# An attention kernel at the start of a batch: the mask's first piece, the normalisation and the last weighted sum change places

### What does this kernel compute?

```python
scores = jnp.einsum('bhtd,bhsd->bhts', q, k) / scale
scores = jnp.where(mask, scores, -jnp.inf)
attn = jax.nn.softmax(scores, axis=-1)
out = jnp.einsum('bhts,bhsd->bhtd', attn, v)
...
x = x + jnp.tanh(g_xattn[0]) * _L0_xattn_ref(_layernorm(x, axis=-1), ctx_1024, mask_BxS2_bf1, ...)
x = x + jnp.tanh(g_ffn[0]) * _L0_ffn_ref(_layernorm(x, axis=-1), ...)
```

### What does the change do?

The diff has three parts. The mask's first piece for batch b+2 is made by ScalarE after the exponentials of the last chunk of batch b, instead of in chunk 0 of batch b+1; its second piece moves from chunk 3 to chunk 0, and the keys' second piece from chunk 1 to chunk 2. Of the four turns of maxima in the chunks 1 and 2, one moves to the end of chunk 0, one stays in the weighted sum of chunk 1, and two stand after the scores of chunk 2; a group's first batch keeps the slots it had. VectorE normalises at the end of chunk 1, ahead of the maxima of chunk 2, and TensorE's last weighted sum of the batch before follows the one before it with no turn between.

```diff
--- before.py
+++ after.py
@@ -56,11 +56,12 @@
 
 
 
-SEG_SLOTS = [(), (2, 3), (0, 2), (2, 3), (0, 3), (0, 2), (0, 2, 3), (0, 2), (0, 2), (0, 2, 3), (0,), ()]
+SEG_SLOTS_FIRST = [(), (2, 3), (0, 2)]
+SEG_SLOTS = [(3,), (2,), (2, 3), (2, 3), (0, 3), (0, 2), (0, 2, 3), (0, 2), (0, 2), (0, 2, 3), (0,), ()]
 MAX_SLOT, ROW_SLOTS = (11, 3), ((0, 1), (0, 1))
 
-KEY_STEPS = {(0, 0): ("ct", 0), (0, 2): ("mask", 0), (1, 2): ("ct", 1), (3, 2): ("mask", 1), (4, 2): ("ct", 2),
-             (5, 2): ("mask", 2), (6, 2): ("c", 0)}
+KEY_STEPS = {(0, 0): ("ct", 0), (0, 2): ("mask", 1), (2, 2): ("ct", 1), (4, 2): ("ct", 2), (5, 2): ("mask", 2),
+             (6, 2): ("c", 0)}
 EARLY = [("ct", 0), ("mask", 0), ("ct", 1)]
 POOL_CT, POOL_C = 5, 7
 O_HI, O_LO = 4, 3
@@ -85,7 +86,7 @@
         for j, (k, slot) in enumerate(ROW_SLOTS):
             plan[k][slot].append(("row", j))
     for k in range(NC):
-        for slot in SEG_SLOTS[k] if has_next else ():
+        for slot in (SEG_SLOTS if has_last else SEG_SLOTS_FIRST + SEG_SLOTS[3:])[k] if has_next else ():
             plan[k][slot].append(("seg", n))
             n += 1
     assert n == (N_SEG if has_next else 0)
@@ -569,6 +570,8 @@
                     if not (first and k == 0):
                         exponentials(b, k, first, lambda: next_keys(k, 1))
                     next_keys(k, 2)
+                    if k == NC - 1 and i + 2 < GB:
+                        masks(b + 2, u, 0)
 
             def load_next(g):
                 act.dma_start(x_next[0:TT, :, :], x[bass.ds(g * GT, GT), :].rearrange("(t p) n -> p t n", p=TT)
@@ -812,10 +815,10 @@
                             for j in range(len(ROW_SLOTS) if k == 0 and not first else 0):
                                 turn += 1
                                 row(u, j, base + turn, a_banks[(turn - 1) % 2])
-                            if k == LAG - 1 and not first:
-                                normalise(b - 1)
                             if not (first and k == 0):
                                 add_shift(b, k, u, base + len(ROW_SLOTS))
+                        if slot == 3 and k == LAG - 2 and not first:
+                            normalise(b - 1)
                         for kind, j in plan[k][slot]:
                             if kind != "row":
                                 turn += 1
@@ -1075,8 +1078,6 @@
                         take(kind, j, g, i, u, v, base, before[0])
 
                 for k in range(NC):
-                    if k == LAG - 1 and not first:
-                        weighted(b - 1, NC - 1, 1 - u, False, lambda: None)
                     if not (first and k == 0):
                         scores(b, k, u, v, first, lambda: fill(k, 0))
                     if first and k == 1:
@@ -1086,6 +1087,8 @@
                         weighted(b, k - LAG, u, first, lambda: fill(k, 2))
                     elif k < LAG - 1 and not first:
                         weighted(b - 1, NC - LAG + k, 1 - u, False, lambda: fill(k, 2))
+                        if k == LAG - 2:
+                            weighted(b - 1, NC - 1, 1 - u, False, lambda: None)
                     else:
                         fill(k, 2)
                     fill(k, 3)
```

### What does the profiler show before the change?

How to read it: one execution, slowest core, us unless ns; L and a number is a source line. 1 busy time by engine, 2 the same in 40 slices (tenths; PEclk the granted TensorE clock), 3 DMA queues, 4 the chain that set the end, 5 groups by cost and what they waited for, 6 DMA issues and landing times.

```text
span 1595.4 us, 35933 instructions
## 1 busy us (share of the span) xinstructions
PE 1507.5 (94%) x15036; PEld 1122.0 (70%) x15036; DVE 1207.7 (76%) x2664; ACT 988.8 (62%) x1409; POOL 972.9 (61%) x490
## 2 busy tenths in 40 slices
PE   6799999999999999999999999999999999999978
PEld 5277777775667777786567777778556777777645
DVE  5688888845788888873788888884578888887255
ACT  5677777765157777874317777776514777777321
POOL 0588888861038888893007888887102888888400
PEclk9799999999999999999999999999999999999979
DMA  9122222211002222131002222221100222220000
GB/s 325 62 56 63 62 76 60 70 32 44 1 25 76 63 74 58 56 68 52 5 1 68 56 63 62 74 61 35 56 1 24 57 76 61 72 61 18 8 0 13
DMA packets 85186, 87.45 MB, mean 55 GB/s; under 512 B 58656, under 2 KB 76288, under 8 KB 85024
## 3 DMA queue, kind: packets, MB, share of 16 engines
q1 hardware_dynamic: 79456, 79.65, 18.1%
q10 hardware_dynamic: 5568, 5.51, 1.2%
HBM read 70.46 MB, written 1.84 MB: 45 GB/s over the span
## 4 chain that ended last, share of the span: by engine, by line
PE 82%; DVE 10%; ACT 3%; issue 2%; DMA 1%; POOL 0%; POOLq 0%; DVEq 0%; SPq 0%
PE o_ps L1058 26%; PE sc_ps L1036 24%; PE sc_ps L959 15%; PE a_ps L1010 7%; PE a_ps L959 5%; DVE sc_ps L790 2%; ACT p_f L530 2%; DVE xn L733 2%; DVE o_f L772 1%; PE o_ps L1010 1%; PE a_ps L1014 1%; DMA p_f<-in_x 1%; PE sc_ps L974 1%; DVE stats L695 1%; DVE xn L708 1%
## 5 line engine op out<-in xcount | busy, mean ns | idle before, releaser
L428 POOL TENSOR_TENSOR p_hl<-p_f,p_hl 125x896 f16<-125x896 f32 x384 | 718.9, 1893 | 428.9 <-ACT p_f L530 428.8
L1058 PEld LDWEIGHTS o_ps<-keys,p_hl 125*128 125x128 f16 x9216 | 531.0, 98 | 88.0 <-POOL p_hl L428 20.9
L1058 PE MATMUL o_ps<-keys,p_hl 125*128 125x129 f16 (+3 forms) x9216 | 561.9, 213 | 10.9 <-POOL p_hl L428 10.9
L1036 PE MATMUL sc_ps<-q_all,keys 128*125 128x448 f16 x2304 | 542.9, 356 | 18.6 <-ACT p_f L530 18.5
L790 DVE SCALAR_TENSOR_TENSOR sc_ps<-sc_ps,mask_c,shift_b 125x896 f32<-125x896 f32 x384 | 444.4, 1157 | 90.6 <-PE sc_ps L1036 75.2
L525 ACT ACTIVATE p_hl<-sc_ps 125x896 f16<-125x896 f32 x384 | 352.2, 917 | 245.7 <-DVE sc_ps L790 245.7
L733 DVE CUSTOM_DVE_ANT_0 xn<-a_ps,mask_b 128x500 f32<-128x500 f32 x609 | 392.5, 674 | 63.1 <-PE a_ps L1010 37.6
L1036 PEld LDWEIGHTS sc_ps<-q_all,keys 128*125 128x125 f16 x2304 | 296.7, 137 | 129.1 <-ACT p_f L530 30.5
L530 ACT ACTIVATE p_f<-sc_ps 125x896 f32<-125x896 f32 x384 | 350.9, 914 | 0.0
L1010 PE MATMUL a_ps<-keys,q_all 128*128 128x500 f16 x609 | 230.7, 380 | 7.3 <-DVE maxes L733 3.1
L634 ACT ACTIVATE p_f<-sc_ps 128x448 f32<-128x448 f32 x56 | 30.4, 543 | 202.0 <-PE sc_ps L959 202.0
(11 more groups left out here) (141 smaller groups left out, 1289.8 us busy)
## 6 DMA issues: line engine op xcount, KB each, us to landing
ct_f<-in_ctxT SPq DMA_DIRECT2D x32, 750.0 KB, 4.3
c_f<-in_ctx SPq DMA_DIRECT2D x32, 750.0 KB
mask_u<-in_maskT SPq DMA_DIRECT2D x32, 187.5 KB
q_all<-in_wqT SPq DMA_DIRECT2D x2, 1024.0 KB, 10.0
keys<-in_wo SPq DMA_DIRECT2D x2, 1024.0 KB, 10.9
p_f<-in_x ACTq DMA_DIRECT2D x4, 448.0 KB, 3.6
xg<-in_x ACTq DMA_DIRECT2D x4, 448.0 KB, 3.8
out<-xg ACTq DMA_DIRECT2D x4, 448.0 KB, 3.2
```

Source lines behind the costliest of these rows:

```text
L428: nc.gpsimd.tensor_tensor(p_hl[0:SP, k % NPB, 1, :], p_f[0:SP, k % 2, :], p_hl[0:SP, k % NPB, 0, :], ALU.subtract).then_inc(p_ready, 1)
L1036: mm = nc.tensor.matmul(sc_ps[k % 2][0:SP, a, 0:HALF], ct[u][kp][:, keys_k], q_all[:, b % GB, qp, a * HALF:(a + 1) * HALF], start=n_pass = ...
L1058: mm = nc.tensor.matmul(o_ps[:, bank, at:at + c1 - c0], p[:, q], cv[u][0:SP, k, c + c0:c + c1], start=k == 0 and t in (0, 3) and n == 0, s ...
```

### How fast was the old version?

| what | before |
|---|---|
| median of three runs | 1597.13 us (1595.94 to 1597.79) |
| profiled execution: its own time, its span | 1597.08 us, 1595.4 us |
| TensorE (PE) busy | 1507.5 us, 94% |
| VectorE (DVE) busy | 1207.7 us, 76% |
| ScalarE (ACT) busy | 988.8 us, 62% |
| GpSimd (POOL) busy | 972.9 us, 61% |
| shares of the chain that ended last | PE 82%, DVE 10%, ACT 3% |
| a maximum on VectorE (L733) | 674 ns mean |
| one mask piece, one keys' piece on ScalarE (L499, L482) | 0.62 us each |

### Did it help?

The edit saved 0.73% of the run time.

| what | before | after |
|---|---|---|
| median | 1597.07 us (1595.94 to 1597.79, 4 runs) | 1584.98 us (1584.15 to 1586.09, 4 runs) |
| ratio | 1 | 0.9927, 95% interval 0.9914 to 0.9941 |
| span of the profiled execution | 1595.4 us | 1583.0 us |

The change is worth 12.1 us, 0.73%. It was forecast at 1588.5 us, 8.6 us less than before.

The account below looks back on a forecast made before the run. TensorE was taken to bound the kernel, except early in a batch, where VectorE does. A gain of 0.5 less 0.13 us, times 24, is about 9 us off 1597.1; predicted 1588.5 us, between 1581 and 1595.5.

Parts of the forecast that it names:

- VectorE bounds the start of a batch: From 285 to 295 us, early in a batch, VectorE, busy 4.96 of 5 us in the second stretch, sets the pace.
- The wait for the mask is what is taken away: At 24 batch starts VectorE waits about 1.0 us for the mask's first piece; making it a batch earlier removes that.
- The normalisation and the shift of chunk 2 start 1.2 us sooner: Normalisation, at 288.38 us, and chunk 2's shift, at 289.54, can start some 1.2 us sooner; last weighted sum ends about 287.13.
- Two maxima instead of one ahead of the next shift give back 0.67 us: On VectorE, two maxima then precede the next shift, giving back 0.67 us; about 0.5 us of gain is left.
- The keys' piece behind the mask's piece costs 0.13 us: At a batch's end ScalarE makes the mask piece first; the keys' first piece comes later, costing TensorE about 0.13 us.
- The sum: Per batch start 0.5 - 0.13 = 0.37 us; times 24 about 9 us; 1597.1 - 9 is about 1588.
- The last batch of a group gains nothing: A group's last batch has no maxima, so the prediction gave it no gain.
- The feared other side: Keys' piece 0.62 us late at chunk 0, TensorE idles 0.6 us 24 times: about 1602.6 us; chance of slower 0.08.

### Why was the prediction right, and which of its steps were off?

The prediction said faster by 8.6 us, and the kernel got faster by 12.1 us (1597.07 to 1584.98 us, ratio 0.9927 with the interval 0.9914 to 0.9941).

The main cause: at the start of a batch VectorE sets the pace, from the end of the last weighted sum of the batch before to the maximum that frees a bank for a product of TensorE in chunk 4. The change takes other maxima out of the way of the normalisation, so that the normalisation and the shift of chunk 2 start 1.08 us sooner, and one maximum more behind that shift gives back 0.61 us. The bank came 12.95 us after the batch's opening transpose before and 12.48 us after, TensorE runs without a pause behind it, and the period fell by as much, from 34.74 to 34.27 us. 24 batches have this start; 24 x 0.475 us is 11.4 us.

- *VectorE bounds the start of a batch.* Right: in six of seven kernels, with parts of the change put in or left out, the period moved with that bank to within 0.02 us. The prediction left out that in the kernel before ScalarE stood nearly as close: chunk 4's scores waited 0.59 us for its exponential of chunk 2, and by an estimate from the spacing of such products in the trace (0.38 us) the bank alone cost only 0.10 us more. Both follow VectorE's shift of chunk 2, so one move freed both.
- *The wait for the mask is what is taken away.* This step was wrong as a cause by itself. With the mask's pieces moved alone the wait of 1.0 us was gone and the kernel took 1599.05 us, against 1595.91 us for the kernel before run beside it: VectorE waited 1.15 us for the product inside the scores of chunk 2 instead, and the normalisation stayed at 8.34 us. With all but the mask's move it took 1615.71 us, with a wait of 2.30 us. So the mask early is a condition for the rest and worth nothing alone. The prediction named this wait but did not put its 1.0 us into the sum, so the sum did not suffer.
- *The normalisation and the shift of chunk 2 start 1.2 us sooner.* They start 1.08 us sooner (8.34 to 7.26 us, 9.50 to 8.42 us). The difference is the stall at the keys' piece, which the prediction took off separately: with that stall away the normalisation started at 7.09 us, 1.25 us sooner, the distance that the prediction had read as 288.38 - 287.13 and rounded.
- *Two maxima instead of one ahead of the next shift give back 0.67 us.* Mis-sized. The two starts 286.29 and 286.88 us show that a maximum costs 0.59 us when the next instruction follows at once: its end overlaps the next one's beginning. 0.67 us is its duration, not its pace. From the shift of chunk 2 to that of chunk 3 the gain went from 1.08 to 0.47 us, 0.61 us less.
- *The keys' piece behind the mask's piece costs 0.13 us.* Nearly right: with the mask's piece behind the keys' piece the period fell by 0.16 us more, to 34.11 us.
- *The sum.* 1.08 - 0.61 is 0.47 us a batch, where the prediction had 0.37. It lost 0.08 us by rounding (1.25 - 0.67 is 0.58, and it went on with 0.5) and 0.06 us by the size of a maximum, and the stall cost 0.04 us more than it had. Over 24 batches that is 2.5 of the 3.5 us between forecast and result. Another 0.3 us is the step from 24 x 0.37, 8.9 us, to the 8.6 us that it gave; the last 0.7 us lies outside the 24 batches and was not traced to a cause.
- *The last batch of a group gains nothing.* Right: it has no maxima to find, its own normalisation came 35.28 us after its opening transpose before and 35.27 us after, and only 24 of the 32 batches changed.

The feared other side, TensorE idle for a whole mask piece 24 times, did not come, as the keys' piece came only about 0.16 us too late for the product that needs it.

VectorE took its instructions in the order in which they stand: with the mask at its old place and the early maximum in front, the shift of chunk 1 began 7.03 us after the opening transpose instead of 4.62, though its scores had been there since 4.40 us. The Trainium skill says the same of VectorE's queue ("PSUM — Partial Sum Buffer", section "Engine vs sequencer instructions"): it is first in, first out; the trace agrees with these 2.30 us of waiting.

### What carries over to other kernels?

A wait in the list is worth only what the instruction behind it can start sooner; look for what that one needs next (here a product 1.15 us later) before the wait is put into a sum. Follow one engine from the event that opens a stretch to the one that another engine waits for, and count instructions by the distance of their starts, not by their durations. In a kernel of equal stages compare the period of a stage: here it repeated within 0.06 us over the 24 batches, where the whole time of the kernel before varied by 3.4 us from run to run. And when two engines stand close together at a pause, as ScalarE and VectorE did here, look for the instruction that leads to both.

### What did the runs show of the hardware that was not expected?

GpSimd, never named as a limit, is busy 20.00 of 20 us in the later part of a batch (from 295 to 315 us with the mask moved alone, and as much before). When it was 0.27 us late into that stretch, it was still 0.26 us late at the batch's end; 19 us after the delay, weights for TensorE waited 0.35 us for it and the products came 0.11 us later. On a full engine a small delay was kept and showed far from its cause.
